# A GNN layer on one core: four of 782 scattered tiles written row by row by SyncE

## The chip, the core and the metric

One core of a Trainium2 chip runs the whole program. The metric is the device time of one execution in microseconds, as the median of several runs. Engines are called by their short names in the profile: PE is TensorE (matrix products), DVE is VectorE, ACT is ScalarE, POOL is GpSimd, SP is SyncE, which here issues transfers and computes nothing. A "q" behind a name (SPq, ACTq) marks what the engine's instruction queue does itself: issuing a transfer, loading a register.

## What is computed

A graph of 6250 nodes and 100000 edges, with 128 features on each. Every edge gets a message from its source node's features and its own embedding; messages are weighted by an attention score and summed by the edge's first end.

```python
edge_h = jnp.concatenate([x[src], edge_embed], axis=1)
edge_m = jnp.einsum('ef,of->eo', edge_h, a)
powers = -jax.nn.leaky_relu(edge_m @ a_2[0], negative_slope=ALPHA)
edge_e = jnp.exp(powers)
e_rowsum = jax.ops.segment_sum(edge_e, src, num_segments=n_nodes)
e_rowsum = jnp.where(e_rowsum == 0.0, 1e-12, e_rowsum)
h_prime = jax.ops.segment_sum(edge_e[:, None] * edge_m, src, num_segments=n_nodes)
return h_prime / e_rowsum[:, None]
```

The node features come from a layer norm and a relu, and the result is added to `x`. In the kernel the product with `a` stands behind the sum, so that what is summed by node is the edge's embedding times its weight.

## The kernel before

Edges lie 128 to a tile, one on each partition. There are 782 tiles, in 98 groups of eight (`GT`); group 97 has six. The sum by node is a sort into 49 windows of 128 nodes, followed by products with one-hot matrices. The work has two halves.

**Feeding a group.** SP loads its embeddings into one of 14 slots of `feed` (`load`, L378) and its places (`load_places`, L384). When both have landed, `announce` (L410 to L413) counts the group on the semaphore `landed`. DVE starts the group (`start_places`, L1148, is its first instruction), works out scores, and computes for each edge the row of the sorted array in DRAM to which it belongs (`dest`, one integer for each edge). ACT scales the rows by their weight (`scale_rows`, L690) and counts the group on `fed`. POOL then scatters its eight tiles, one indirect transfer each (L580): 128 rows of 132 numbers (528 bytes) go to the 128 rows of `ordered_rows` that `dest` names. Its completion counts on one of seven semaphores `scattered`. A slot is loaded again when the scatter of the group that it held, 14 before, is complete.

**Reading back in chunks.** Groups belong to six chunks of 7, 14, 34, 26, 12 and 5 groups. When all groups of a chunk are scattered, the sorted array is read back in steps of 1024 rows (`back`). DVE and ACT make one-hots for a step, PE multiplies (L926), DVE adds to the totals (L1234, L1239). A hand-written `PLAN` says how steps of one chunk and feeding of later groups alternate on DVE, ACT and PE. In it groups 88 to 91 end, and group 92 is started, ahead of chunk 3's steps (groups 55 to 80); groups 92 to 97 end inside these; chunk 4 (groups 81 to 92, 19 steps) and chunk 5 (groups 93 to 97, 12 steps) follow with nothing beside them.

**SP's program** is one sequence. For i from 0 to 83 a turn of its loop waits until group i is scattered, loads group i + 14, announces group i + 12, waits until DVE has started group i + 11, and loads the places of group i + 15. Between turns 76 and 77 it loads x again for the end (L466), five transfers. Turn 83 loads the last group in two parts (L478, L481). Behind turn 83 it starts chunk 4 itself: `start_chunk` (L490 to L494) waits for the scatters of groups up to 92 and reads the first five steps of chunk 4, later those of chunk 5. ACT issues all other reads (L706).

Of the kernel before, what the change touches and what calls it, by code (L numbers as in the profile page):

```python
# [15 lines left out]
ENGINE = mybir.EngineType  # L16

P = 128
# [11 lines left out]
GT = 8  # L30
RG = 7
# [8 lines left out]
FIRST_GROUP = [sum(CHUNKS[:c]) for c in range(len(CHUNKS))]  # L40
END_GROUP = [sum(CHUNKS[:c + 1]) for c in range(len(CHUNKS))]
# [3 lines left out]
STEPS = sum(NSTEPS)  # L45
# [6 lines left out]
SLOTS = 2 * RG  # L52
ROW = FEAT + 4
# [12 lines left out]
LAST_TILES = COLS + 1 - (GROUPS - 1) * GT  # L66
NO_CHECK = "the table's entries are clamped on chip"
# [6 lines left out]

PLAN = [
    ("stats",), ("hots", 0), ("dots", 0, 12), ("count", 0), ("dots", 12, 17), ("base", 0), ("dots", 17, WINDOWS), ("nodes",),
# [49 lines left out]
def share(total, part, parts):  # L129

    return range(total * part // parts, total * (part + 1) // parts)
# [53 lines left out]
def gnn_kernel(nc, x, src, edge_attr, a, a_2, out):  # L185
    ctx = ExitStack()
    with ctx:
        def sb(name, shape, dt):
            return ctx.enter_context(nc.sbuf_tensor(name, shape, dt))

        def sem(name):
            return ctx.enter_context(nc.semaphore(name))

        ordered = nc.dram_tensor("ordered_rows", [STEPS * GT * P, ROW], F32, kind="Internal").ap()
# [4 lines left out]
        feed = sb("feed", [P, SLOTS * GT * ROW], F32)  # L199
        back = sb("back", [P, BACKS * GT * ROW], F32)  # L200
        acc = sb("acc", [P, (BUCKETS + SPAN - 1) * ROW], F32)
        table = sb("table", [65, STEPS * GT], I32)
# [7 lines left out]
        dest = sb("dest", [P, SLOTS * GT], I32)  # L210
# [101 lines left out]
        x_sem = [sem(f"x{n}") for n in range((WINDOWS - 1) // X_PART + 1)]  # L312
        load_sem = [sem(f"load{k}") for k in range(RG)]
        place_sem = [sem(f"place{k}") for k in range(RG)]
        filled = [sem(f"filled{c}") for c in range(len(CHUNKS))]
        scattered = [sem(f"scattered{k}") for k in range(RG)]
        back_sem = [sem(f"back{k}") for k in range(RG)]
# [32 lines left out]
        LAST = len(CHUNKS) - 1  # L350
# [6 lines left out]

        def scatters(k, c):

            return GT * -(-(END_GROUP[c] - k) // RG) - (GT - LAST_TILES if c == LAST and k == RG - 1 else 0)  # L360

        def row_tags(slot):

# [12 lines left out]
        def _(sp):  # L376
            def load(g, slot, k):
                sp.dma_start(row_tags(slot)[:, :, 0:FEAT], edge_cols[:, bass.ds(g * GT, GT), :])\  # L378
                  .then_inc(load_sem[k], 16)
# [28 lines left out]
            def announce(r, k):  # L408

                sp.wait_ge(load_sem[k], 16 * (r + 1))  # L410
                sp.wait_ge(place_sem[k], 16 * (r + 1))
                sp.sem_inc(landed, 1)

            def next_places(r, k):

                sp.wait_ge(place_hot_done, r * RG + k + AHEAD - PLACE_BUFS + 1)
                load_places(r * RG + k + AHEAD, (k + AHEAD) % RG)
# [7 lines left out]
            for g in range(1, RG + LEAD):  # L425
# [3 lines left out]
                if g < RG:  # L429
                    load(RG + g, RG + g, g)  # L430

            def pass_ahead(r, k):

                r, k = r + (k + LEAD) // RG, (k + LEAD) % RG
                announce(r, k)
                if not isinstance(r, int) or r * RG + k + AHEAD < GROUPS:
                    next_places(r, k)

            def later_round(r):

                for k in range(RG):
                    if not isinstance(r, int):
                        if k == 0:
                            fill(r + FILL_AHEAD, c)
                    elif (r, k) in fill_at:
                        fill(fill_at[r, k], fill_chunk[fill_at[r, k]])
                    elif k == 0 and 3 <= r < UNITS - FILL_AHEAD:
                        fill(r + FILL_AHEAD, fill_chunk[r + FILL_AHEAD])
                    sp.wait_ge(scattered[k], 16 * GT * r)
                    load((r + 1) * RG + k, ((r + 1) % 2) * RG + k, k)  # L450
                    pass_ahead(r, k)

            for r in range(1, 3):
                later_round(r)
            for c in [*range(1, len(CHUNKS)), None]:
                rounds = [r for r in range(3, ROUNDS - 2) if (fill_chunk + [None] * FILL_AHEAD)[r + FILL_AHEAD] == c]
                if len(rounds) < 3 or c is None:
                    for r in rounds:
                        later_round(r)
                else:  # L460
                    with sp.Fori(rounds[0], rounds[-1] + 1) as r:
                        later_round(r)
            sp.wait_ge(leaky_done, LAST_OVER + 1)
            sp.wait_ge(dest_done, LAST_OVER + 1)
            for dst, part in x_windows(fin_x):
# [1 line left out]
            own = self_part.rearrange("p (w r) -> p w r", r=ROW)  # L467
            r = ROUNDS - 2
            for k in range(RG):
                sp.wait_ge(scattered[k], 16 * GT * r)  # L470
                slot = ((r + 1) % 2) * RG + k
                if k < RG - 1:
                    load((r + 1) * RG + k, slot, k)
                else:


                    last = feed_g[:, slot, :].rearrange("p (u r) -> p u r", r=ROW)
                    sp.dma_start(last[:, 0:LAST_FULL, 0:FEAT],  # L478
                                 edge_cols[:, COLS - LAST_FULL:COLS, :]).then_inc(load_sem[k], 16)
                    sp.wait_ge(load_sem[k], 16 * (r + 2))  # L480
                    sp.dma_start(last[0:TAIL, LAST_FULL, 0:FEAT], edge_attr[COLS * P:EDGES, :]).then_inc(load_sem[k], 16)  # L481
                    sp.wait_ge(load_sem[k], 16 * (r + 3))
                pass_ahead(r, k)
            for k in range(LEAD, RG):
                announce(ROUNDS - 1, k)

            def start_chunk(c):

                for k in range(RG):
                    sp.wait_ge(scattered[k], 16 * scatters(k, c))  # L490
                for S in range(FIRST_STEP[c], FIRST_STEP[c] + FETCH):
                    k = S % RG
                    sp.wait_ge(step_done, S - RG + 1)
                    sp.dma_start(back_g[:, k:k + 1, :], ordered_g[bass.ds(S, 1), :, :].rearrange("g p r -> p g r")).then_inc(back_sem[k], 16)  # L494

            start_chunk(LAST - 1)
            sp.wait_ge(self_saved, 16)
            sp.dma_start(own_rows, own[:, :, 0:FEAT]).then_inc(final_loaded, 16)
# [11 lines left out]
        def _(pool):  # L510
# [49 lines left out]
            def scatter_round(r, parity):  # L560
                for k in range(RG):
                    slot = parity * RG + k

                    first = isinstance(r, int) and r == 0 and k == 0
                    if not first:
                        pool.wait_ge(fed, r * RG + k + 1)
                    if not isinstance(r, int) or r > 0:

                        pool.wait_ge(scattered[k], r * (16 * GT))
                    if isinstance(r, int) and r * RG + k in FIRST_GROUP:  # L570
                        of = FIRST_GROUP.index(r * RG + k)
                        pool.wait_ge(filled[of], 16 * fill_chunk.count(of))
                    pool.sem_inc(released, 1)
                    for u in range(LAST_TILES if isinstance(r, int) and r == ROUNDS - 1 and k == RG - 1 else GT):
                        n = slot * GT + u
                        if first and u < GT - 1:
                            pool.wait_ge(first_rows, u + 1)
                        elif first:
                            pool.wait_ge(fed, 1)
                        pool.indirect_dma_start(  # L580
                            out=ordered, out_offset=bass.IndirectOffsetOnAxis(ap=dest[:, n:n + 1], axis=0),
                            in_=feed[:, n * ROW:(n + 1) * ROW], in_offset=None,
                        ).then_inc(scattered[k], 16)

            r = 0
            while r < ROUNDS:
                run = 0
                while r + run < ROUNDS - 1 and not any(RG * (r + run) <= g < RG * (r + run + 1) for g in FIRST_GROUP):
                    run += 1
                if r % 2 == 0 and run >= 4:  # L590
                    with pool.Fori(r // 2, (r + run) // 2) as i:
                        scatter_round(2 * i, 0)
                        scatter_round(2 * i + 1, 1)
                    r += run // 2 * 2
                else:
                    scatter_round(r, r % 2)
                    r += 1

            pool.wait_ge(final_loaded, 16 * FINAL_LOADS)
            for n in range(1, FIN_UNITS, 2):  # L600
                at = slice(NW * n, NW * n + NW)
# [4 lines left out]
        def _(act):  # L606
# [102 lines left out]
            def start_chunk(c):  # L709

                if 0 < c < LAST - 1:

                    act.wait_ge(step_done, FIRST_STEP[c] - RG + FETCH)
                for q in range(RG):
                    act.wait_ge(scattered[q], 16 * scatters(q, c))
                if c < LAST - 1:
                    for S in range(FIRST_STEP[c], FIRST_STEP[c] + FETCH):
                        read_back(S, S % RG)
# [637 lines left out]
```

## Time and profile before

| what | value |
|---|---|
| median of 3 runs | 1101.97 us (1101.53 to 1102.05) |
| the profiled execution's own time | 1100.45 us |
| its span | 1098.7 us |
| busy POOL / DVE / PE / ACT | 768.8 / 849.3 / 757.9 / 578.5 us |
| chain of waits, by engine | POOL 34%, DVE 23%, PE 20%, issue 16% |
| scatters (L580) | 782 |

The span is the time between the first and the last instruction of the profile; the execution's own time holds a little more. Busy shares are means over stages with different limits: the chain of waits, followed back from the last instruction, names POOL for the second half of the span and PE for the last 80 us.

### The profile page before, as it was taken

What the parts mean: (1) busy time and instruction counts of PE and PEld (TensorE: products, weight loads), DVE (VectorE), ACT (ScalarE), POOL (GpSimd) and SP (SyncE); (2) the same over time, 40 slices, a digit from 0 to 9 for tenths busy, and PEclk for the clock granted to TensorE, in tenths of its full rate; (3) what the DMA queues carried; (4) which work ended last, traced back from release to release, by engine and by line L of the source; (5) the groups of instructions that cost most, each with busy time, mean ns of one, the idle gap of its engine ahead of it and who ended that gap; (6) DMA issues with size and microseconds to landing.
All of it is one profiled execution on the core that took longest, in us unless ns stands there. A gap on an engine that the chain in (4) does not pass through costs nothing.

```text
span 1098.7 us, 23956 instructions
## 1 busy us (share of the span) xinstructions
PE 757.9 (69%) x6169; PEld 558.1 (51%) x6170; DVE 849.3 (77%) x3481; ACT 578.5 (53%) x1790; POOL 768.8 (70%) x825
## 2 busy tenths in 40 slices
PE   2467755377748678656465678876586589877996
PEld 1235632165526466523233566664464377766886
DVE  7988788888987578888787666568788856736988
ACT  4544822355545456533343565555275358765775
POOL 3377777777777777777777777777777777777402
PEclk9999955587857778755555787786697589988999
DMA  9998999999599796769485997986878797739844
GB/s 315 354 381 318 319 379 362 385 361 357 143 311 332 231 315 183 253 206 293 120 283 165 383 333 231 363 254 206 277 223 223 259 297 237 211 95 373 314 133 117
DMA packets 205805, 299.25 MB, mean 272 GB/s; under 512 B 19399, under 2 KB 144550, under 8 KB 205574
## 3 DMA queue, kind: packets, MB, share of 16 engines
q1 hardware_dynamic: 156292, 152.29, 44.8%
q10 hardware_dynamic: 24386, 92.86, 23.6%
q0 software_dynamic: 25024, 52.90, 13.6%
q8 instruction: 43, 0.70, 0.3%
q14 instruction: 60, 0.49, 0.1%
HBM read 162.73 MB, written 135.26 MB: 271 GB/s over the span
## 4 chain that ended last, share of the span: by engine, by line
POOL 34%; DVE 23%; PE 20%; issue 16%; DVEq 3%; DMA 3%; ACT 1%; SPq 0%; POOLq 0%; ACTq 0%
POOL ordered_rows L580 33%; PE psum L926 9%; DVE junk L1160 4%; DVE ring L1004 3%; PE psum L889 2%; DVE chosen L1183 2%; PE psum L840 2%; DVE zed L1192 2%; DVE row_parts L1154 2%; PE psum L812 2%; DVE bits L1127 1%; DVEq L345 1%; DMA back<-ordered_rows 1%; DVE acc L1234 1%; PE psum L835 1%
## 5 line engine op out<-in xcount | busy, mean ns | idle before, releaser
L580 POOL DMA_INDIRECT ordered_rows<-feed,dest x782 | 752.2, 962 | 272.0 <-issue 235.7
L926 PE MATMUL psum<-back,hots 128*128 128x129 f32 x2240 | 351.0, 317 | 25.2 <-DVE hots L1265 17.6
L926 PEld LDWEIGHTS psum<-back,hots 128*128 128x128 f32 x2240 | 316.0, 223 | 62.1 <-issue 60.6
L736 ACT ACTIVATE apart<-lanes,back 128x128 bf16<-128x128 bf16 x498 | 160.4, 389 | 254.8 <-PE psum L926 201.1
L690 ACT ACTIVATE feed<-feed 128x128 f32<-128x128 f32 (+1 forms) x784 | 239.8, 388 | 2.6 <-issue 0.3
L1160 DVE SCALAR_TENSOR_TENSOR junk<-feed,psum 128x128 bf16<-128x128 f32 x784 | 197.9, 280 | 0.7 <-DVE group_rows L1014 0.3
L835 PE MATMUL psum<-base_parts,pick 64*128 64x400 bf16 x196 | 70.2, 451 | 102.1 <-DVE chosen L1183 99.5
L889 PE MATMUL psum<-score_parts,place_hot 128*128 128x50 bf16 x2352 | 94.7, 201 | 58.5 <-issue 17.3
L1239 DVE TENSOR_TENSOR acc<-acc,psum 128x387 f32 (+1 forms) x109 | 60.7, 557 | 94.7 <-PE psum L926 50.3
L682 ACT ACTIVATE feed<-leaky 128x8 f32<-128x8 f32 (+2 forms) x98 | 20.5, 209 | 213.5 <-DVE leaky L1197 213.1
L889 PEld LDWEIGHTS psum<-score_parts,place_hot 128*128 128x128 bf16 x2352 | 88.3, 107 | 86.4 <-issue 78.3
L1265 DVE TENSOR_TENSOR hots<-psum,back 128x512 f32<-128x512 f32 (+1 forms) x140 | 104.0, 743 | 10.3 <-DMA back<-ordered_rows 10.3
L840 PE MATMUL psum<-ring,ones_bf 128*128 (+7 forms) x686 | 109.3, 319 | 0.0
L840 PEld LDWEIGHTS psum<-ring,ones_bf 128*128 128x128 bf16 x686 | 71.5, 121 | 74.4 <-issue 51.8
L913 PE MATMUL psum<-zeros 1*128 1x387 bf16 x140 | 50.0, 357 | 71.8 <-DVE acc L1239 71.8
L740 ACT ACTIVATE hots<-apart 128x512 f32<-128x512 bf16 (+1 forms) x140 | 81.6, 583 | 4.4
L812 PE MATMUL psum<-ring,slide 128*64 128x400 bf16 x98 | 37.9, 540 | 58.4 <-DVE row_parts L1154 47.3
L1154 DVE TENSOR_TENSOR row_parts<-psum,ring 128x400 f32<-128x400 f32 x98 | 55.9, 570 | 28.4 <-PE psum L842 27.6
L1183 DVE TENSOR_TENSOR chosen<-psum,ring 128x400 f32<-128x400 f32 x98 | 55.9, 571 | 25.0 <-PE psum L889 16.3
L835 PEld LDWEIGHTS psum<-base_parts,pick 64*128 64x128 bf16 (+1 forms) x196 | 12.0, 102 | 116.5 <-issue 53.4
L1160 DVE DVE_READ_ACCUMULATOR junk<-feed,psum 128x1 f32 x784 | 64.5, 82 | 0.0
L1192 DVE TENSOR_REDUCE zed<-chosen 128x8 f32<-128x408 f32 x98 | 56.7, 578 | 9.7 <-DVE chosen L1183 7.6
(156 smaller groups left out, 749.0 us busy)
## 6 DMA issues: line engine op xcount, KB each, us to landing
back<-ordered_rows ACTq DMA_DIRECT2D x130, 528.0 KB
ordered_rows<-empty SPq DMA_DIRECT2D x15, 3696.0 KB, 18.2
feed<-in_edge_attr SPq DMA_DIRECT2D x97, 512.0 KB, 7.8
place_rows<-places SPq DMA_DIRECT2D x98, 256.0 KB, 4.6
ordered_rows<-empty ACTq DMA_DIRECT2D x5, 3696.0 KB, 18.5
ordered_rows<-feed,dest POOLq DMA_INDIRECT x782
back<-ordered_rows SPq DMA_DIRECT2D x10, 528.0 KB
self_part<-acc ACTq DMA_DIRECT2D x1, 3234.0 KB, 15.3
```

Source lines behind the costliest of these rows:

```text
L580: pool.indirect_dma_start(out=ordered, out_offset=bass.IndirectOffsetOnAxis(ap=dest[:, n:n + 1], axis=0), in_=feed[:, n * ROW:(n + 1) * RO ...
L690: last = act.activation(emb, emb, ACT.Copy, scale=tags[:, u, PROB:PROB + 1])
L736: act.activation(apart[:, v * P:(v + 1) * P], lanes[:, :], ACT.Abs, bias=tags[:, u, PLACE:PLACE + 1], scale=-1.0).then_inc(apart_done, 1)
L740: act.activation(hots[:, u0 + n:u0 + GT, :].rearrange("p u n -> p (u n)"), apart[:, 0:mine * P], ACT.Relu, bias=1.0, scale=-1.0).then_inc( ...
L835: pe.matmul(bank(SCORES, 0, GT * BUCKETS), group, base_parts[:, c % 2, part:part + 1, :].to_broadcast([ROWS, GT, BUCKETS]), start=part == ...
L840: pe.matmul(bank(SCORES, (u + 1) * BUCKETS, (GT - 1 - u) * BUCKETS), ones_bf[:, :], hots_of(g, u, 1).to_broadcast([P, GT - 1 - u, BUCKETS] ...
L889: last = pe.matmul(bank(SCORES, u * BUCKETS, BUCKETS), place_hot[:, u * P:(u + 1) * P], score_parts[:, part, :], start=part == 0, stop=par ...
L926: last = pe.matmul(psum[:, bass.ds(outs[u], FEAT + 1)], hots[:, hot_buffer(k) * GT + u, :], back[:, n:n + FEAT + 1], start=False, stop=u = ...
L1154: dve.tensor_tensor(row_parts[:, :, :], bank(SCORES, 0, GT * BUCKETS).rearrange("p (t w) -> p t w", w=BUCKETS), hots_ring[:, bass.ds(ring_ ...
L1160: dve.scalar_tensor_tensor(out=junk[:, u, :], in0=feed[:, bass.ds(((g % SLOTS) * GT + u) * ROW, FEAT)], scalar=1.0, in1=bank(CONSTS, EDGE_ ...
L1192: dve.tensor_reduce(zed[:, :], chosen[:, :, :], axis=AX_X, op=ALU.add).then_inc(zed_done, 1)
L1265: dve.tensor_tensor(hots[:, u0:u0 + n, :], bank(CONSTS, LANES, P).rearrange("p (a n) -> p a n", a=1).to_broadcast(shape), tags[:, 0:n, PLA ...
```

## The change

SP writes the eighth tile of groups 66, 75, 84 and 93, 128 transfers of one row each. `fetch_places` waits until the group is fed, copies the tile's 128 row numbers into one partition of `table` and waits for that. `rows_out` loads eight numbers into registers at a time and issues eight transfers. For the first three groups this is spread over SP's turns: the numbers are fetched in turn 57, 66 or 75, and each of the eight turns behind it issues 16 rows. For group 93 everything stands behind the last turn, ahead of the reads of chunk 4. POOL leaves those four tiles out. Waits on `scattered` count one less where it applies; SP and ACT also wait for the rows (`row_sem`) before a chunk is read, and SP before a slot is loaded again. SP's loop is written out, since its turns now differ.

```diff
+ROW_TILES = {66: 57, 75: 66, 84: 75, 93: None}
+ROW_U, BATCH = GT - 1, 8
...
+        def scatters_in(k, rounds):
+
+            return GT * rounds - sum(g % RG == k and g // RG < rounds for g in ROW_TILES)
...
+            def fetch_places(g):
+
+                sp.wait_ge(fed, g + 1)
+                at = (g % SLOTS) * GT + ROW_U
+                sp.dma_start(table[0:1, 0:P], dest[:, at:at + 1]).then_inc(row_dest, 16)
+                sp.wait_ge(row_dest, 16 * (list(ROW_TILES).index(g) + 1))
+
+            def rows_out(g, lo, hi):
+
+                at = ((g % SLOTS) * GT + ROW_U) * ROW
+                for b in range(lo, hi):
+                    _, rows = nc.values_load_multi_w_load_instructions(
+                        table[0:1, b * BATCH:(b + 1) * BATCH], engines=[ENGINE.SP],
+                        min_val=0, max_val=STEPS * GT * P - 1, skip_runtime_bounds_check_because=NO_CHECK)
+                    for j, row in enumerate(rows):
+                        p = b * BATCH + j
+                        row = nc.s_assert_within(row, 0, STEPS * GT * P - 1, skip_runtime_bounds_check_because=NO_CHECK)
+                        sp.dma_start(ordered[bass.ds(row, 1), :], feed[p:p + 1, at:at + ROW]).then_inc(row_sem[g], 16)
+
+            def some_rows(i):
+
+                for g, first in ROW_TILES.items():
+                    if first is not None and i == first:
+                        fetch_places(g)
+                    elif first is not None and first < i <= first + 8:
+                        batches = share(P // BATCH, i - first - 1, 8)
+                        rows_out(g, batches.start, batches.stop)
+
+            def slot_free(g):
+
+                if g - SLOTS in ROW_TILES:
+                    sp.wait_ge(row_sem[g - SLOTS], 16 * P)
...
-                    sp.wait_ge(scattered[k], 16 * GT * r)
+                    sp.wait_ge(scattered[k], 16 * scatters_in(k, r))
+                    slot_free((r + 1) * RG + k)
                     load((r + 1) * RG + k, ((r + 1) % 2) * RG + k, k)
                     pass_ahead(r, k)
+                    some_rows((r - 1) * RG + k)
...
-                if len(rounds) < 3 or c is None:
-                    for r in rounds:
-                        later_round(r)
-                else:
-                    with sp.Fori(rounds[0], rounds[-1] + 1) as r:
-                        later_round(r)
+                for r in rounds:
+                    later_round(r)
...
+                for g in ROW_TILES:
+                    if FIRST_GROUP[c] <= g < END_GROUP[c]:
+                        sp.wait_ge(row_sem[g], 16 * P)
...
+            fetch_places(93)
+            rows_out(93, 0, P // BATCH)
             start_chunk(LAST - 1)
...
                     for u in range(LAST_TILES if isinstance(r, int) and r == ROUNDS - 1 and k == RG - 1 else GT):
+                        if u == ROW_U and isinstance(r, int) and r * RG + k in ROW_TILES:
+                            continue
```

How SP's queue changes in turn 76 and around it: `feed<-in_edge_attr` is the load of a group, `place_rows` its places, `ring<-in_x` the loads of x. Before:

```order
L378 DMA feed<-in_edge_attr 128x8x128 [waits scattered6]
L384 DMA place_rows<-places 128x1024 [waits load4,place4,place_hot_done]
L466 DMA ring<-in_x 128x12x128 [waits dest_done,leaky_done]
L466 DMA ring<-in_x 128x12x128 x3
L466 DMA ring<-in_x 106x128
L378 DMA feed<-in_edge_attr 128x8x128 [waits scattered0]
```

After, the end of turn 75 with the numbers of group 84 (`table<-dest`) and the beginning of turn 76 with the first of its 16 rows (`ordered_rows<-feed 1x132`), and then the last of these:

```order
L445 DMA table<-dest 1x128x1 [waits fed]
L387 DMA feed<-in_edge_attr 128x8x128 [waits scattered6,row_dest]
L393 DMA place_rows<-places 128x1024 [waits load4,place4,place_hot_done]
L452 TENSOR_LOAD table
L458 ISA
L458 DMA ordered_rows<-feed 1x132
...
L458 DMA ordered_rows<-feed 1x132
L506 DMA ring<-in_x 128x12x128 [waits dest_done,leaky_done]
L506 DMA ring<-in_x 128x12x128 x3
L506 DMA ring<-in_x 106x128
L387 DMA feed<-in_edge_attr 128x8x128 [waits scattered0]
```

Between a turn's places and the loads of x, and likewise in each of the seven turns behind, stand two register loads and 16 pairs of a register instruction (ISA) and a transfer.

SP's queue at the end, where chunk 4 is started. Before:

```order
L481 DMA feed<-in_edge_attr 32x128 [waits load6]
L494 DMA back<-ordered_rows 128x1056 [waits place4,load6,load4,load5,place5,place6,scattered4,scattered5,scattered3,scattered6,scattered2,step_done,scattered1,scattered0]
L494 DMA back<-ordered_rows 128x1056 [waits step_done] x4
```

After, behind the last 16 rows of group 84:

```order
L445 DMA table<-dest 1x128x1 [waits load5,place5,load6,place6,fed]
L452 TENSOR_LOAD table [waits row_dest]
L458 ISA
L458 DMA ordered_rows<-feed 1x132
...
L458 DMA ordered_rows<-feed 1x132
L539 DMA back<-ordered_rows 128x1056 [waits scattered5,scattered4,scattered6,scattered3,rows84,scattered2,step_done,scattered1,scattered0]
L539 DMA back<-ordered_rows 128x1056 [waits step_done] x4
```

The reads of chunk 4 moved behind a wait for `fed` of group 93, 16 register loads and 128 transfers.

## Rows read from the trace of the kernel before

**Rows 1.** The page's costliest groups: line, operation, count, busy us, mean ns, idle before
```profile
L580 POOL DMA_INDIRECT ordered_rows<-feed,dest x782 | 752.2, 962 | 272.0 <-issue 235.7
```

**Rows 2.** Timeline of POOL, 930 to 1100 us: start us, duration us, what
```profile
986.18 0.96 POOL L580 DMA_INDIRECT ordered_rows<-feed,dest  x1 [0.31 <-issue]
...
1032.88 0.96 POOL L580 DMA_INDIRECT ordered_rows<-feed,dest  x1 [0.30 <-issue]
```

**Rows 3.** The chain that ended last, 860 to 1000 us: start, us, what
```profile
984.92 2.28 DMA ordered_rows<-feed,dest
987.26 6.03 DMA back<-ordered_rows
993.31 0.97 DVE hots L1265
```

**Rows 4.** Timeline of PE, 955 to 1075 us, between chunks 3 and 4
```profile
982.96 2.05 PE L926 MATMUL psum<-back,hots 128*128 128x129 f32 x16
...
994.40 3.80 PE L926 MATMUL psum<-back,hots 128*128 128x129 f32 x16 [9.12 <-DVE hots L1265]
```

**Rows 5.** Timeline of SP's queue, 420 to 870 us, its turns 76 to 80
```profile
834.91 10.47 SPq L466 DMA_DIRECT2D ring<-in_x  x5
845.42 2.17 SPq L378 DMA_DIRECT2D feed<-in_edge_attr  x1
847.72 1.65 SPq L384 DMA_DIRECT2D place_rows<-places  x1
...
865.85 0.38 SPq L378 DMA_DIRECT2D feed<-in_edge_attr  x1
```

**Rows 6.** Timeline of SP's queue, 860 to 1100 us, from turn 82 on
```profile
897.83 0.35 SPq L384 DMA_DIRECT2D place_rows<-places  x1
898.23 0.43 SPq L478 DMA_DIRECT2D feed<-in_edge_attr  x1
906.09 0.34 SPq L481 DMA_DIRECT2D feed<-in_edge_attr  x1
987.26 3.00 SPq L494 DMA_DIRECT2D back<-ordered_rows  x5
```

**Rows 7.** Timeline of DVE, its first instruction for groups 89 to 93
```profile
848.04 0.48 DVE L1148 TENSOR_SCALAR place_hot<-place_rows,lane 128x1024 bf16<-128x1024 bf16 x1
854.95 0.48 DVE L1148 TENSOR_SCALAR place_hot<-place_rows,lane 128x1024 bf16<-128x1024 bf16 x1
862.24 0.49 DVE L1148 TENSOR_SCALAR place_hot<-place_rows,lane 128x1024 bf16<-128x1024 bf16 x1
872.03 0.48 DVE L1148 TENSOR_SCALAR place_hot<-place_rows,lane 128x1024 bf16<-128x1024 bf16 x1
897.33 0.48 DVE L1148 TENSOR_SCALAR place_hot<-place_rows,lane 128x1024 bf16<-128x1024 bf16 x1
```

**Rows 8.** Timeline of ACT, the scaling that ends groups 84 and 93
```profile
828.33 2.44 ACT L690 ACTIVATE feed<-feed 128x128 f32<-128x128 f32 x8
...
929.15 2.14 ACT L690 ACTIVATE feed<-feed 128x128 f32<-128x128 f32 x7
```

**Rows 9.** Queue instructions by line: ns min/median/max, first and last start
```profile
L384 SPq DMA_DIRECT2D place_rows<-places x98: 340/355/20597, 15.6 to 897.8; - x98
L494 SPq DMA_DIRECT2D back<-ordered_rows x10: 327/430/1009, 987.3 to 1037.4; - x10
L378 SPq FUSED_REGOPS  x80: 37/75/129, 248.6 to 754.9; - x80
L345 PEldq TENSOR_LOAD <-table x140: 587/597/2200, 219.2 to 1066.8; - x140
```

**Rows 10.** Timeline of SP's queue in its loop, 420 to 870 us
```profile
430.06 0.35 SPq L384 DMA_DIRECT2D place_rows<-places  x1
430.64 0.38 SPq L378 DMA_DIRECT2D feed<-in_edge_attr  x1
```

**Rows 11.** The page's transfers: KB each, median us from issue to landing
```profile
ring<-in_src SPq DMA_DIRECT2D x1, 0.1 KB, 3.7
```

More of the change, by code:

```diff
@@ L314, in gnn_kernel @@
         place_sem = [sem(f"place{k}") for k in range(RG)]
+        row_dest = sem("row_dest")
+        row_sem = {g: sem(f"rows{g}") for g in ROW_TILES}
         filled = [sem(f"filled{c}") for c in range(len(CHUNKS))]
@@ L358, in scatters @@
         def scatters(k, c):
-            return GT * -(-(END_GROUP[c] - k) // RG) - (GT - LAST_TILES if c == LAST and k == RG - 1 else 0)
+            return scatters_in(k, -(-(END_GROUP[c] - k) // RG)) - (GT - LAST_TILES if c == LAST and k == RG - 1 else 0)
+        def scatters_in(k, rounds):
+            return GT * rounds - sum(g % RG == k and g // RG < rounds for g in ROW_TILES)
         def row_tags(slot):
@@ L469, in _ @@
             for k in range(RG):
-                sp.wait_ge(scattered[k], 16 * GT * r)
+                sp.wait_ge(scattered[k], 16 * scatters_in(k, r))
                 slot = ((r + 1) % 2) * RG + k
+                slot_free((r + 1) * RG + k)
                 if k < RG - 1:
@@ L483, in _ @@
                 pass_ahead(r, k)
+                some_rows((r - 1) * RG + k)
             for k in range(LEAD, RG):
@@ L567, in scatter_round @@
                     if not isinstance(r, int) or r > 0:
-                        pool.wait_ge(scattered[k], r * (16 * GT))
+                        pool.wait_ge(scattered[k], 16 * scatters_in(k, r))
                     if isinstance(r, int) and r * RG + k in FIRST_GROUP:
@@ L589, in _ @@
                     run += 1
-                if r % 2 == 0 and run >= 4:
+                if r % 2 == 0 and run >= 4 and not any(RG * r <= g < RG * (r + run) for g in ROW_TILES):
                     with pool.Fori(r // 2, (r + run) // 2) as i:
@@ L715, in start_chunk @@
                     act.wait_ge(scattered[q], 16 * scatters(q, c))
+                for g in ROW_TILES:
+                    if FIRST_GROUP[c] <= g < END_GROUP[c]:
+                        act.wait_ge(row_sem[g], 16 * P)
                 if c < LAST - 1:
```

## Prediction, made before the changed kernel was timed

> **What bounds the kernel now.** I read the page's table of costly groups first. GpSimd (POOL) issues 782 scatters of one tile each, 752.2 us busy and 235.7 us of issue time between them [rows 1]; no other engine is occupied for so long. Next I read its timeline near the end: from 986.18 to 1032.88 there are 37 scatters, each beginning as the one before is over, so a scatter costs 46.70/37 = 1.262 us and a group of eight 10.1 us [rows 2]. The reader is to see that nothing stands between them: POOL is never starved there. It is also far behind its supply: group 93 was ready at 929.15 + 2.14 = 931.3 [rows 8], and POOL came to it at 986.18.
>
> The chain of waits then says where POOL's pace reaches the end. The last scatter of group 92, at 984.92, releases SyncE's (SP's) reads of chunk 4 at 987.26; their landing releases VectorE's one-hots at 993.31 [rows 3]. TensorE's last products of chunk 3 begin at 982.96 and take 2.05, and the next ones start at 994.40 [rows 4]. From there it runs chunks 4 and 5 without a gap that matters. So **the moment at which SP issues the reads of chunk 4 sets the end**, microsecond for microsecond: now it is 987.26, and there SP waits for POOL alone, having nothing else to do since 906.09 [rows 6].
>
> **What leaves POOL.** Four scatters go, 4 x 1.262 = 5.05 us. Three of them (groups 66, 75, 84) lie ahead of group 92's end, so chunk 4 could start 3 x 1.262 = 3.79 us earlier, at about 983.5. The fourth, of group 93, lies in chunk 5, whose reads come later and behind chunk 4's products; I cost it at nothing.
>
> **What SP gets.** 512 transfers of one row (528 bytes), each with a register instruction ahead of it, 64 loads of eight registers from SBUF, and four small transfers of row numbers that SP waits for. No row of the trace shows a one-row transfer at a register's address. The nearest: an SP transfer takes 0.355 us to issue (median of 98), whatever waits aside, and the shortest read of chunk 4 took 0.327; a register instruction took 0.075 in the middle and 0.037 at least; an eight-value load from the same table took 0.597 on TensorE's queue in the middle and 0.587 at least [rows 9]. The gap between two transfers issued back to back is 898.23 - 897.83 - 0.35 = 0.05 [rows 6]. I take 0.355 + 0.075 + 0.05 + 0.6/8 = **0.555 us a row**: 8.9 us for the 16 rows of one turn of SP's loop, 71.0 us for a whole tile. The low end is 0.327 + 0.037 + 0.05 + 0.587/8 = 0.487. The high end is the loop's own pace from one transfer to the next with a register instruction between, 430.64 - 430.06 = 0.58 [rows 10], with the load 0.655. I take the middle values since the queue is not crowded late in the run.
>
> At this place the Trainium skill speaks for the change: its page "DMA: Bandwidth & Descriptors", section "Issuing engines are not separate DMA queues", says that issuing from several engines only saves the time in which the sequencer starts a DMA, usually small beside the DMA. By that rule SP's rows would be as good as free and the sum would end at the gain of 3.79 us. The rows here speak against it for transfers this small: an issue takes 0.355 us of SP, and 128 of them are 45 us in a row.
>
> **Tiles 66 and 75.** One turn of SP's loop then holds 8.9 us of rows beside about 0.9 us of its two other transfers, and POOL's group gives it 10.1 us. I cost these at nothing: the loads of edges run 14 groups ahead of the scatters and hide it. Without that cover the high end would add (10.5 + 0.9 - 10.1) x 8 = 10 us a tile.
>
> **Tile 84.** Here cover is thin. SP now runs loads for groups 90 to 97 in this stretch, and also five bulky loads of x that hold it for 10.47 us from 834.91 [rows 5]. VectorE begins groups 89, 90, 91 and 92 at 848.04, 854.95, 862.24 and 872.03 [rows 7], right behind SP: the announcement of group 89 follows SP's load that ends at 847.59, that of group 92 the load of 865.85 [rows 5]. Groups up to 92 are begun ahead of chunk 3's steps in VectorE's program. With the change, in us:
> - Group 84 is ready at 828.33 + 2.44 = 830.8 [rows 8]; the row numbers are there 0.4 + 3.7 later (the landing of the smallest load [rows 11]), 834.9.
> - Next turn: 0.9 + 8.9 of rows, 844.7; x loads 10.5, 855.2; the load behind them 2.2: group 89 announced at 857.4, 9.4 late.
> - The next two announcements: + 1.65 + 8.9 + 0.4 = 868.3, then + 0.5 + 8.9 + 0.4 = 878.1; group 92 another 9.8 later, 887.9, which is **15.9 late**. VectorE's own pace is no slower (24.0 from 89 to 92), so it follows SP.
>
> Chunk 3 thus starts some 16 us late and with it group 93, which is fed inside it: ready at 931.3 + 15.9 = 947.2. SP's own turns come out earlier: load 81 at 897.7, load 82 at 907.5, a wait for VectorE's group 93 (897.33 + 15.9 = 913.2), rows to 922.6; the last load, 7.9 until its second part (898.23 to 906.09 [rows 6]), some 4 for that to land (by [rows 11]), rows to 944.
>
> **Tile 93.** This one is written in one piece, and the reads of chunk 4 stand behind it in SP's program. 947.2 + 4.1 for the numbers + 71.0 = 1022.3. Against 987.26 that is **35.0 us later**. Chunk 3 itself ends near 985 + 16 = 1001, well before, so the two delays do not add. POOL, 55 us behind its supply, is not starved by 16.
>
> **Sum.** The profiled execution took 1100.45, 1.5 below the median 1101.97 of the runs. 1100.45 + 35.0 = 1135.5; on the scale of the median **1137.0 us**. At the low price of a row the same steps give group 92 some 12.6 late and 943.9 + 4.1 + 62.3 = 1010.3, +23: 1125. At the high price it is 22.4 late, 953.7 + 4.1 + 83.8 = 1041.6, +54: 1156.
>
> **Rivals.**
> *SP's rows are cheap* (the other sign). A one-row transfer might need far less of the sequencer than one of 128 partitions. For it: no such row in the trace. Against: issue time does not follow size there, 0.34 for the 32 rows of the last load [rows 6] against 0.355 for 128 [rows 9]. It decides at about 0.33 us a row, load and register included: then group 84's rows make chunk 3 some 6 us late, and 937.3 + 4.1 + 42.2 = 983.6 is where POOL would be. Below that the gain of 3.79 us stands: 1098.2. The shortest issue alone is 0.327. That rule of the Trainium skill, in the section named above, would come out here.
>
> *The queue pushes back.* The five reads of chunk 4 took 3.00 us to issue, 0.6 each [rows 6], and the x loads 2.1 each [rows 5]. If rows cost 0.6 + 0.075 + 0.075 = 0.75, then 16 take 12.0 and 128 take 96.0; group 92 is 28 late, and 959 + 4.1 + 96 is behind SP's own arrival (about 963), so 1063: +76, 1178. For it: many small transfers in one queue. Against: those were half a megabyte each, and rows are 528 bytes.
>
> *The lag does not reach VectorE* (x loads held up less once they are spread out). Then SP's own eight turns decide, reaching tile 93 near 940: 940 + 4.1 + 71 = 1015, +28: 1130. It lies within the forecast's own range, 1125 to 1156.
>
> **Chances.** Forecast 0.80 (the last rival in it), rows cheap 0.09, push-back 0.11. A measurement of this kernel can tell 0.2% (2.2 us) from no change. Faster 0.06 and same 0.03 both come from the cheap rows, near their threshold; all else is slower, 0.91. The range leaves out the cheap rows, the part of push-back above 0.7 us a row, and little else: 1115 to 1168.
>
> **What would show it.** SP's timeline: 128 row issues in one block, from about 951 to 1022, each turn 0.45 to 0.65 us from row to row, and the reads of chunk 4 right behind the last. The chain of waits would pass through SP in place of POOL between 950 and 1020. POOL's scatters: 778, pace 1.26 as before, over near 1028, ahead of chunk 4's start. VectorE's groups 89 to 92 some 9 to 16 us later than now; TensorE idle between chunks 3 and 4 for 20 us or more in place of 9. If the row pitch is under 0.33 the sign is wrong; if VectorE's group 92 starts at 872 as now, the step on tile 84 is wrong and only tile 93's price stands.

## The result

The changed kernel takes 1142.39 us (median of 4 runs, 1135.59 to 1144.55) against 1102.01 of the kernel before: 1.0353 times the time, 95% interval 1.0331 to 1.0375. The profiled execution took 1142.51 us, 42.1 more than the one of before (1100.45).

Lines of the page of the changed kernel: the span, the scatters, the chain's shares by engine, and the new transfers.

```profile
span 1140.8 us, 25182 instructions
...
DVE 33%; PE 28%; SPq 19%; issue 12%; DVEq 5%; DMA 2%; ACT 1%; ACTq 0%; POOL 0%; POOLq 0%
...
L629 POOL DMA_INDIRECT ordered_rows<-feed,dest x778 | 748.9, 963 | 271.8 <-issue 235.1
...
ordered_rows<-feed SPq DMA_DIRECT2D x512, 0.5 KB
```

POOL's pace has not changed (963 ns a scatter, against 962 in [rows 1]); there are four scatters fewer. But POOL is gone from the chain of waits, which held it for 34% of the span, and SP's queue has 19%.

The chain that ended last, changed kernel, 960 to 1045 us (start, us, what):

```profile
959.91 1.56 ACT feed L739 x5
961.49 2.46 DMA table<-dest
963.96 0.69 SPq L452
964.83 0.28 SPq L458
...
965.69 0.22 SPq L458
...
966.10 0.22 SPq L458
...
967.99 0.78 SPq L452
...
1027.01 0.78 SPq L452
1031.38 3.55 DMA back<-ordered_rows
1034.95 0.97 DVE hots L1317
1036.04 3.81 PE psum L978 x16
```

This is the place of [rows 3]. There, POOL's scatter released the reads of chunk 4 at 987.26. Here group 93's last scaling ends at 961.5, its row numbers land 2.5 later, and SP's loads of registers (L452) and rows (L458) follow each other until 1031; only then do the reads go out, at 1031.38, **44.1 us later**. TensorE stands idle for 20.96 us meanwhile (9.12 in [rows 4]):

```profile
1014.75 0.33 PE L965 MATMUL psum<-zeros 1*128 1x387 bf16 x1
1036.04 3.81 PE L978 MATMUL psum<-back,hots 128*128 128x129 f32 x16 [20.96 <-DVE hots L1317]
```

The same delay in the timeline of SP's queue, with the turns of group 84's rows ahead of it:

```profile
842.03 0.51 SPq L445 DMA_DIRECT2D table<-dest  x1
846.18 0.39 SPq L387 DMA_DIRECT2D feed<-in_edge_attr  x1
846.72 0.48 SPq L393 DMA_DIRECT2D place_rows<-places  x1
848.22 7.33 SPq L458 DMA_DIRECT2D ordered_rows<-feed  x16
855.66 9.99 SPq L506 DMA_DIRECT2D ring<-in_x  x5
865.69 1.46 SPq L387 DMA_DIRECT2D feed<-in_edge_attr  x1
...
961.49 0.51 SPq L445 DMA_DIRECT2D table<-dest  x1
964.83 66.24 SPq L458 DMA_DIRECT2D ordered_rows<-feed  x128
1031.38 2.33 SPq L539 DMA_DIRECT2D back<-ordered_rows  x5
```

The load behind the x loads, at 845.42 in [rows 5], is now at 865.69. VectorE's first instruction for groups 89 to 92 in the changed kernel, with the idle time ahead of it and what ended that:

```profile
867.26 0.49 DVE L1200 TENSOR_SCALAR place_hot<-place_rows,lane 128x1024 bf16<-128x1024 bf16 x1 [9.34 <-SPq L421]
878.09 0.49 DVE L1200 TENSOR_SCALAR place_hot<-place_rows,lane 128x1024 bf16<-128x1024 bf16 x1 [3.95 <-SPq L421]
888.04 0.49 DVE L1200 TENSOR_SCALAR place_hot<-place_rows,lane 128x1024 bf16<-128x1024 bf16 x1 [2.52 <-SPq L421]
899.85 0.55 DVE L1200 TENSOR_SCALAR place_hot<-place_rows,lane 128x1024 bf16<-128x1024 bf16 x1 [1.93 <-SPq L421]
```

All four waited for SP's announcement (L421), which none did in [rows 7]. Group 92 starts 27.8 us later than before. What SP's new instructions take (ns min/median/max):

```profile
L458 SPq FUSED_REGOPS  x512: 37/37/51, 650.9 to 1030.7; - x171
L458 SPq MOVE ordered_rows<-feed x512: 29/29/38, 651.0 to 1030.8; - x171
L458 SPq DMA_DIRECT2D ordered_rows<-feed x512: 223/227/1532, 651.1 to 1030.8; - x171
...
L452 SPq TENSOR_LOAD <-table x64: 694/791/2774, 650.1 to 1027.0; - x64
```

A row's transfer is issued in 0.227 us, two thirds of a 128-partition one [rows 9]; with two register instructions and the gaps it comes to about 0.41 from row to row (966.10 - 965.69), and the next load of registers, at 972.09, begins 4.10 after the one at 967.99: that is the price of eight rows with their load.

### The profile page after: what moved, and what is told of

Read it like the earlier page. It is cut to its first block, busy times and chain, and to the rows that moved or that the text cites. A ratio compares the mean times of both kernels' runs of the same rounds, so it can differ in the third digit from the quotient of the medians.

```text
span 1140.8 us, 25182 instructions
## 1 busy us (share of the span) xinstructions
PE 770.6 (68%) x6169; PEld 563.5 (49%) x6170; DVE 849.9 (75%) x3481; ACT 578.6 (51%) x1790; POOL 765.6 (67%) x821
## 4 chain that ended last, share of the span: by engine, by line
DVE 33%; PE 28%; SPq 19%; issue 12%; DVEq 5%; DMA 2%; ACT 1%; ACTq 0%; POOL 0%; POOLq 0%
PE psum L978 14%; SPq L458 10%; DVE junk L1212 7%; SPq L452 4%; DVE ring L1056 3%; SPq L393 3%; DVE chosen L1235 3%; PE psum L941 3%; PE psum L892 2%; DVE zed L1244 2%; DVE bits L1179 2%; DVE row_parts L1206 2%; DVEq L350 2%; PE psum L864 2%; PE psum L887 2%
## 5 line engine op out<-in xcount | busy, mean ns | idle before, releaser
L892 PE MATMUL psum<-ring,ones_bf 128*128 (+7 forms) x686 | 112.4, 325 | 0.0
L652 POOL TENSOR_TENSOR ring<-ring,feed 128x384 f32<-128x384 f32 x8 | 8.0, 1003 | 95.6 <-ACT feed L831 95.6
L1200 DVE TENSOR_SCALAR place_hot<-place_rows,lane 128x1024 bf16<-128x1024 bf16 (+1 forms) x98 | 50.0, 510 | 19.5 <-SPq L421 17.7
```

The lines of the kernel that those rows point to most:

```text
L892: pe.matmul(bank(SCORES, (u + 1) * BUCKETS, (GT - 1 - u) * BUCKETS), ones_bf[:, :], hots_of(g, u, 1).to_broadcast([P, GT - 1 - u, BUCKETS] ...
```

## The experiments

Ten kernels in eleven runs. All compute the whole result; each differs from the changed kernel as its diff says, and each time is compared with the kernel before as measured beside it. Where a kernel has no tile of group 93, the two lines of `fetch_places(93)` and `rows_out(93, ...)` are gone as well.

**No tile at all.** The written-out loop alone.

```diff
-ROW_TILES = {66: 57, 75: 66, 84: 75, 93: None}
+ROW_TILES = {}
```

> The changed program with no tile given to SyncE: its loop stays written out, GpSimd scatters all 782 tiles. Theory (the rows cost, not the form of the program): the time of before, 1102 us within 1. Rival (the written-out loop itself holds SyncE up): above 1104.

Measured: 1102.11 us, 1.0004 times before (0.9995 to 1.0013). The form of the program costs nothing that can be measured. Its profile also shows how far one execution lies from another: VectorE's group 92 starts at 875.4 and chunk 4 is read at 989.25, 3.4 and 2.0 later than in the profile of before. Differences of this size between two profiles can be chance.

**Group 93 alone.**

```diff
+ROW_TILES = {93: None}
```

> Only the tile of group 93, in one block ahead of the reads of chunk 4. Theory (the block is queued ahead of those reads): group 93 is ready at 931.3 as in before, its numbers 3.3 later, 128 rows at the measured 0.525 are 67, so the reads go out near 1002 in place of 987.3: +14.5, some 1116.5. Rival (the loss comes from the spread tiles and the block is covered by the wait for GpSimd): 1102.

Measured: 1114.16 us, 1.0111 (1.0090 to 1.0132). SP's queue:

```profile
932.73 0.58 SPq L445 DMA_DIRECT2D table<-dest  x1
936.15 66.26 SPq L458 DMA_DIRECT2D ordered_rows<-feed  x128
1002.72 2.59 SPq L539 DMA_DIRECT2D back<-ordered_rows  x5
```

The block begins as soon as group 93 is fed, and the reads stand behind its last row: +15.5 against 987.26 (13.5 against the run with no tile), of which the runs show 12.7. POOL's wait covers the first 51 us of the block and no more.

**The three spread tiles alone.**

```diff
+ROW_TILES = {66: 57, 75: 66, 84: 75}
```

> Only the tiles of groups 66, 75 and 84, spread over SyncE's turns; nothing stands ahead of the reads of chunk 4. Theory (the late announcements push chunk 3 back, about 28 us in the changed kernel): chunk 3 ends near 1013, and chunk 4's first product begins right behind it in place of 994.4: +19, some 1121. Rival (only the block of group 93 costs, the rest is a pure gain of three scatters): 1098.

Measured: 1117.39 us, 1.0138 (1.0107 to 1.0170). VectorE starts group 92 at 900.9, as late as with all four tiles, and TensorE goes from chunk 3 into chunk 4 with no pause for the reads; these go out from 992.88 on and themselves wait for TensorE to free their buffers. So the end waits neither for POOL nor for the reads but for a chunk 3 that began late. Together the two parts lose 12.7 + 15.9 = 28.6 us, the whole change 40.4: they do more than add, since the block of group 93 waits for a group that the spread tiles have made late.

**Groups 66 and 75 alone.**

```diff
+ROW_TILES = {66: 57, 75: 66}
```

> Only the tiles of groups 66 and 75. Theory as predicted (their rows are hidden by the loads that run ahead): a gain of two scatters, 2.5 us, 1099.5. Rival (the 9.6 us by which VectorE was late at group 88 in the changed kernel come from these two tiles and pass into chunk 3): chunk 3 ends near 995, 1103 to 1104.

Measured: 1101.46 us, 0.9997 (0.9986 to 1.0008): neither the gain nor the loss. SP's queue at a fill of zeros in turn 63, in turn 66, and at the reads of chunk 4:

```profile
699.82 0.41 SPq L408 DMA_DIRECT2D ordered_rows<-empty  x1
700.29 0.57 SPq L387 DMA_DIRECT2D feed<-in_edge_attr  x1
700.99 12.46 SPq L393 DMA_DIRECT2D place_rows<-places  x1
...
745.13 0.41 SPq L387 DMA_DIRECT2D feed<-in_edge_attr  x1
...
986.68 8.61 SPq L539 DMA_DIRECT2D back<-ordered_rows  x5
```

The transfer of places two behind the fill is held for 12.46 us. At the same place before, SP's queue had:

```profile
685.91 0.39 SPq L399 DMA_DIRECT2D ordered_rows<-empty  x1
697.06 0.39 SPq L378 DMA_DIRECT2D feed<-in_edge_attr  x1
698.04 4.78 SPq L384 DMA_DIRECT2D place_rows<-places  x1
```

The transfer was held there as well, and even longer after the fill: until 16.9 us behind its start, against 13.6 with rows. But there SP had issued the fill and then waited for POOL, so that most of the time passed inside that wait. Now the rows of turn 62 stand ahead of the fill and put it off by 13.9 us, past the wait, and SP stands still for the rest. The load of turn 66, at 723.65 before (727.38 in the run with no tile), is 21 us late (18), VectorE's group 92 starts at 884.2 (8.8 later than with no tile), and the pause of 9.1 us between chunks 3 and 4 [rows 4] is used up. The reads go out as POOL allows, but the five take 8.61 us, since their buffers are still in use by chunk 3. Two scatters were gained and hidden.

**Group 93 with larger register loads.** As the run with group 93 alone, and:

```diff
-ROW_U, BATCH = GT - 1, 8
+ROW_U, BATCH = GT - 1, 16
```

> Only the tile of group 93, with sixteen row numbers to a register load in place of eight. Theory (the block lasts as long as SyncE's own instructions take: 0.39 us from row to row, about 1 us for a load of registers): eight loads fewer, 8 us off the 67 of the block, some 1106 in place of 1114. Rival (the rows are held back by the transfers' landing or the queue, not by SyncE's instructions): 1114 as with eight.

Measured: 1109.32 us, 1.0089 (1.0058 to 1.0121), with single runs from 1107.3 to 1118.5; the median is 4.8 below the run with eight to a load. The block in the timeline of SP's queue, and its register loads by line (ns min/median/max):

```profile
934.76 62.35 SPq L458 DMA_DIRECT2D ordered_rows<-feed  x128
```

```profile
L452 SPq TENSOR_LOAD <-table x8: 1242/1284/1397, 933.2 to 989.0; - x8
```

The block follows SP's own instructions: it is 3.9 us shorter, and it also began 1.4 us earlier in this profile. Half of the expected 8 is missing, for the most part because a load of sixteen takes 1.284 us and not 0.79. The rival, that the queue or the landing holds the rows back, would have left the block as long as it was (66.24 and 66.26 us with eight to a load); the intervals of the two times overlap, so the block in the traces decides here, not the times.

**Group 84 alone.**

```diff
+ROW_TILES = {84: 75}
```

> Only the tile of group 84, spread over turns 76 to 83 with the loads of x among them. Theory (this tile alone makes group 92 some 13 us late, and the 9 us in which TensorE waits between chunks 3 and 4 cover most of it): 1106. Rival (the loss with three spread tiles is the lag that the first two bring along): 1101, no change.

Measured: 1104.73 us, 1.0025 (1.0009 to 1.0042), with single runs from 1099.2 to 1107.3. VectorE's group 92 starts at 886.65, 14.6 later than before (11.3 than in the run with no tile), close to the 15.9 of the prediction. The pause between chunks 3 and 4 covers most of it; 3 to 4 us remain.

**Groups 66 and 75, the fills moved.** Two fills of zeros go from turns 63 and 70 to turns 45 and 52, where SP writes no rows.

```diff
+ROW_TILES = {66: 57, 75: 66}
...
+        fill_at.update({(7, 3): 18, (8, 3): 19})
...
-                    elif k == 0 and 3 <= r < UNITS - FILL_AHEAD:
+                    elif k == 0 and 3 <= r < UNITS - FILL_AHEAD - 2:
```

> The tiles of groups 66 and 75, with the two zero fills that lay in the turns of their rows (turns 63 and 70) moved ahead to turns 45 and 52. Theory (the transfer behind a fill is held about 10 us, which SyncE with rows to write can't make up; so the lag of 21 us at turn 66 goes, and chunk 3 starts on time): the gain of two scatters shows, 1099.5. Rival (the rows alone bring the lag): 1101.5, as with the fills in place.

Measured: 1099.32 us, 0.9979 (0.9968 to 0.9990). The lag at turn 66 was halved rather than removed (load at 733.7: 10 us late against before, 6 against the run with no tile; what is left was not traced), VectorE's group 92 is back at 872.4, and TensorE has its pause again. The gain of two scatters shows.

**Three tiles, fills and loads of x moved.** The last kernel with group 84's tile added, and the five loads of x placed behind the last turn, ahead of the reads of chunk 4.

```diff
+ROW_TILES = {66: 57, 75: 66, 84: 75}
...
-            sp.wait_ge(leaky_done, LAST_OVER + 1)
-            sp.wait_ge(dest_done, LAST_OVER + 1)
-            for dst, part in x_windows(fin_x):
-                sp.dma_start(dst, part).then_inc(final_loaded, 16)
...
-            fetch_places(93)
-            rows_out(93, 0, P // BATCH)
+            sp.wait_ge(leaky_done, LAST_OVER + 1)
+            sp.wait_ge(dest_done, LAST_OVER + 1)
+            for dst, part in x_windows(fin_x):
+                sp.dma_start(dst, part).then_inc(final_loaded, 16)
             start_chunk(LAST - 1)
```

> The tiles of groups 66, 75 and 84, the two fills moved ahead to turns 45 and 52, and the five loads of x moved behind the last turn. Theory (a turn with 16 rows alone is 9.1 us, shorter than GpSimd's group of 10.1; what hurt were the bulky transfers between): group 92 starts within 5 us of before, three scatters are gained, 1098.3. Rival (the rows of group 84 push chunk 3 back by themselves): 1103 or more.

Measured: 1099.24 us, 0.9976 (0.9964 to 0.9989). The same kernel once more, beside a control:

> The three spread tiles with fills and x loads moved, once more beside its own control on one chip. Theory: two to four us below the control without tiles, up to the 3.8 of three scatters. Rival: within 1 us of the control.

Measured: 1098.14 us, 0.9968 (0.9956 to 0.9979). Its queue near the reads of chunk 4, and TensorE's first products of that chunk:

```profile
925.96 15.97 SPq L541 DMA_DIRECT2D ring<-in_x  x5
984.73 2.98 SPq L536 DMA_DIRECT2D back<-ordered_rows  x5
```

```profile
991.60 3.81 PE L977 MATMUL psum<-back,hots 128*128 128x129 f32 x16 [6.24 <-DVE hots L1316]
```

The x loads lie in SP's long wait, the reads go out in 2.98 us right behind POOL, at 984.73 in place of 987.26 (985.41 in the first of the two runs), and TensorE still has a pause: POOL's pace is the end's pace again, three scatters shorter. This version is 0.3% faster than the kernel before, and so faster than both. The fills alone were moved in the run above; the x loads were not moved alone, so their share is not known.

**The control.** Fills and x loads moved as in the last kernel, `ROW_TILES = {}`.

> The control for the last run: two fills moved to turns 45 and 52 and the loads of x behind the last turn, but no tile given to SyncE. Theory (what the end waits for is GpSimd's scatters, still 782): the time of before, 1101 to 1102. Rival (the new places of the fills and loads bring the gain, not the tiles): 1099 as with three tiles.

Measured: 1102.66 us, 1.0010 (1.0000 to 1.0020). The reads go out at 989.58. Moving the bulky transfers gains nothing by itself; what the kernel with three tiles gains, 4.5 us against this control on the same chip, comes with the tiles. That is a little more than the 3.8 expected at most.

**All four tiles, fills and x loads moved** (these behind the reads of chunk 4).

> All four tiles, with the two fills moved ahead and the loads of x behind the reads of chunk 4. Theory (without the lag only the block of group 93 is left ahead of those reads, and the two losses did not add by themselves but through the late group 93): as with that tile alone, 1113. Rival (the block costs more when the spread tiles come before it): 1125 or more.

Measured: 1118.05 us, 1.0151 (1.0136 to 1.0166). The expectation of 1113 missed by 5. The part it was about held: group 93 is fed in time, the block runs from 933.70, and the reads go out at 1000.26, earlier than with that tile alone. But the x loads, put behind those reads, met them:

```profile
1002.69 29.14 SPq L544 DMA_DIRECT2D ring<-in_x  x5
...
1038.44 14.29 SPq L536 DMA_DIRECT2D back<-ordered_rows  x5
```

They held the queue for 29.14 us (10.47 in [rows 5]), and TensorE has a pause of 3.62 us at 1056.63, inside the steps behind, that the run with group 93 alone does not have. From the reads to the end it takes 115.9 us in the profile, 111.6 with that tile alone. That the pause is most of this difference is likely by its place and size; it was not tried apart.

## Why the prediction was right, and where a step missed

*The end's pace.* Held. The moment of chunk 4's reads sets the end: 44.1 us later there, 42.1 in the execution's time. With the tiles placed so that SP is free in time, the reads follow POOL and the gain of three scatters appears. Of the signs named ahead, the block of 128 rows (965 to 1031, not 951 to 1022), SP in the chain, TensorE's idle time (20.96 us) and POOL's pace came; POOL was over at 1030.4. VectorE's groups 89 to 92 were 19 to 28 us late, not the 9 to 16 named.

*What leaves POOL.* Held as far as the runs can tell. The forecast is 3.79 us for three scatters; the kernel that shows the gain was measured twice, at 1.9 and 3.1 below before, and at 4.5 below its control.

*A row's price.* 0.555 us predicted; measured (1031.07 - 963.96)/128 = 0.524. That it came so near is luck: two errors of opposite sign. The transfer takes 0.227 in place of 0.355, so issue time does depend on the transfer's form, which the rows read before had not shown; the load of eight registers takes 0.791 in place of 0.6, and the steps between cost more than one gap. The Trainium skill ("DMA: Bandwidth & Descriptors", section "Issuing engines are not separate DMA queues") says that starting a DMA is usually short beside the DMA itself. For a single row the trace agrees, as the chain of waits shows at the last row of group 75, whose landing SP waits for:

```profile
838.39 0.23 SPq L458
838.81 1.08 DMA ordered_rows<-feed
```

What does not follow is that such rows are as good as free: 128 issues on one engine come one after the other, and here they took SP 67 us, more than the whole loss.

*Groups 66 and 75.* This step missed. The prediction put them at nothing, since 8.9 + 0.9 us of a turn fit into POOL's 10.1 and the loads run 14 groups ahead. It left out the fill of zeros that lies in each tile's eight turns, behind which SP's queue holds a transfer for 12.5 us in turn 63 and 9.6 in turn 70 (in the run with these two tiles). Before, SP's waits for POOL took most of that in; SP with rows to write has no such slack: 21 us late at turn 66, VectorE 8.8 late at group 92. Alone it is hidden in TensorE's pause; on top of group 84's lag it is not.

*Group 84.* Held by itself (14.6 late against 15.9). In the changed kernel it was 27.8. Most of the excess is the lag of the first two tiles: with group 84 alone VectorE starts group 92 at 886.65, with all three spread tiles at 900.9.

*Group 93.* Fed at 961.5 in place of 947.2. The lag of the first two tiles, which the prediction had at nothing, is most of these 14.3 us: group 92 started 27.8 late and not 15.9, which is 11.9 of them; the other 2.4 are not traced. The block was 4 us shorter than forecast and its row numbers landed in 2.5 us in place of 4.1, so the reads went out at 1031, 9 us behind the 1022 forecast. That the time is only 5 above 1137 is in part luck: from the reads to the end it took 111.1 us in place of 113.2, and the median here lies 0.1 below the profiled execution, not 1.5 above it.

*The rivals.* Cheap rows: the transfer alone is cheaper than any seen before, yet the whole row is above the 0.33 at which the sign would turn. Push-back by the queue: not among the rows (0.41 from one to the next), but behind fills and x loads. That the lag does not reach VectorE: it did, with four waits for SP.

## What to carry to other kernels

Before work goes from a busy engine to a queue that looks idle, list what stands behind it in that queue and when each of those is due: here 67 us of row issues were put ahead of five reads on which the end hung, where the engine relieved gained 1.26. Small transfers at addresses from registers cost their issuer half a microsecond each here, so price them by the issuer's instructions, not by their bytes. And a queue that keeps pace on average still falls behind where a bulky transfer holds it, once its idle waits no longer take the hold in; moving such transfers out of the crowded stretch turned the loss of the three spread tiles (1.4%) into a gain (0.2 to 0.3%). The tile of group 93 stayed a loss in every kernel that had it.

## What was not expected of the hardware

A one-row transfer is issued in 0.227 us (0.219 in the two runs with group 93 alone), one over 128 partitions in 0.355. A register load from SBUF takes 0.79 us for eight values and 1.28 for sixteen, so by an estimate from these two a value more costs about 0.06 and the load itself some 0.3. Behind a fill of 3.7 MB the same queue does not finish issuing the second transfer until 11 to 17 us after the fill: 16.9 in turn 63 before, 13.6 and 10.8 in turns 63 and 70 of the run with groups 66 and 75. In these figures rows in the queue do not lengthen it; they change how much of it SP spends standing still.
